# The item product and the first column group of a graph layer: two stages or one

## The edit

The item product is computed in 26 trios of 128 x 384 instead of 20 quads, in two PSUM banks instead of four. Two trios are computed ahead; the other 24 stand in TensorE's program of the first column group, one ahead of every third adjacency tile, always two trios ahead of the tile that uses it. The two-row matmul that put the bias into the bank is gone: VectorE adds the bias, from a copy in all 128 partitions, into a new buffer `h_full`, ScalarE rounds that to `h_hi`, VectorE subtracts to `h_lo`. The item features come in 13 pieces of 768 columns, between the adjacency tiles in the DMA queue, into two buffers of their own. The programs of the first group are written out on every engine; the loops cover the other four.

```diff
-QUAD = 4
-QUADS = -(-N_ITEM // (QUAD * P))
-H_BANKS = 4
-ITEM_Y = 4 * QUAD * P
-ITEM_SLOT = 2
-ITEM_PIECES = 1 + A_SLOTS - ITEM_SLOT
+TRIO = 3
+TRIOS = CHUNKS // TRIO
+TRIO_W = TRIO * P
+H_BANKS = 2
+LEAD = 2
+ITEM_SLOTS = 2
+PIECE_TRIOS = A_SLOTS // TRIO
+PIECES = TRIOS // PIECE_TRIOS
+PIECE_W = PIECE_TRIOS * TRIO_W
+REM_AT = CHUNKS - TRIO
...
+            def load_piece(piece):
+                slot = piece % ITEM_SLOTS
+                if piece >= ITEM_SLOTS:
+
+                    sp.wait_ge(h_done, PIECE_TRIOS * (piece - ITEM_SLOTS + 1))
+                sp.dma_start(items[:, slot, :], item_t[:, piece * PIECE_W:(piece + 1) * PIECE_W]).then_inc(item_loaded[slot], 16)
+
+            def load_tile(splits, tile, s):
+
+                sp.wait_ge(lo_written[s], splits)
+                sp.dma_start(a_ring[:, s, 0:GROUP_W], adj_tiles[bass.ds(tile, 1), :, 0:GROUP_W].rearrange("o p n -> (o p) n")).then_inc(a_loaded[s], 16)
+
+            def load_rem(g):
+
+                sp.wait_ge(acc_done, g * ACC_BANKS + FREE)
+                for k in range(ACC_BANKS):
+                    row = k * ROWS_BLOCK
+                    sp.dma_start(a_rem[row:row + REM, :], adj_rem[bass.ds(g * ACC_BANKS + k, 1), :, :].rearrange("o p n -> (o p) n")).then_inc(rem_loaded, 16)
+
             sp.dma_start(wi[:, :], w_item_t).then_inc(w_item_loaded, 16)
-            sp.dma_start(bi[:, :], b_item).then_inc(bias_loaded, 16)
-            for i in range(ITEM_PIECES):
-                at = 0 if i == 0 else piece_end[i - 1]
-                sp.dma_start(item_cols(at, piece_end[i] - at), item_t[:, at:piece_end[i]]).then_inc(item_loaded[i], 16)
+            sp.dma_start(items[:, 0, 0:TRIO_W], item_t[:, 0:TRIO_W]).then_inc(item_first_loaded, 16)
+            sp.dma_start(bi[:, :], b_item_rows).then_inc(bias_loaded, 16)
+            load_tile(FREE, 0, 0)
+            sp.dma_start(items[:, 0, TRIO_W:PIECE_W], item_t[:, TRIO_W:PIECE_W]).then_inc(item_loaded[0], 16)
+            load_tile(FREE, 1, 1)
+            load_piece(1)
+            for s in range(2, A_SLOTS):
+                load_tile(FREE, s, s)
+            sp.dma_start(items_rem[:, :], item_t[:, CHUNKS * P:N_ITEM]).then_inc(item_rem_loaded, 16)
             sp.dma_start(wu[:, :], w_user_t).then_inc(user_loaded, 16)
             for k in range(ACC_BANKS):
                 row = k * ROWS_BLOCK + REM
                 sp.dma_start(h_rem[row:row + 1, :], b_user).then_inc(user_loaded, 16)
                 sp.dma_start(a_rem[row:row + 1, :], ones_row).then_inc(ones_loaded, 16)
+            for turn in range(1, LOADS):
+                if turn == REM_AFTER:
+                    load_rem(0)
+                if turn + 1 < PIECES:
+                    load_piece(turn + 1)
+                for s in range(A_SLOTS):
+                    load_tile(turn + FREE, turn * A_SLOTS + s, s)
...
+            def h_round_hi(trio):
+
+                act.wait_ge(h_summed, trio + 1)
+                nc.scalar.copy(h_hi[:, trio * TRIO:(trio + 1) * TRIO, :], h_full[:, trio % H_BANKS, :, :]).then_inc(h_hi_set, 1)
...
+            def first_group():
+                h_round_hi(0)
+                for c in range(CHUNKS):
+                    round_hi(0, c)
+                    if c % TRIO == 0 and c // TRIO + 1 < TRIOS:
+                        h_round_hi(c // TRIO + 1)
+                    k, at = divmod(c - SCALAR_LOOP_AT, BODY)
+                    if 0 <= k < UNITS:
+                        layer_norm(0, k, at + SCALAR_LOOP_AT)
...
-            for q in range(QUADS):
-                full = min(QUAD, CHUNKS - q * QUAD)
-                dve.wait_ge(quad_hi, q + 1)
-                nc.vector.tensor_tensor(h_lo[:, q * QUAD:q * QUAD + full, :],
-                                        spare[q % H_BANKS][:, 0:full * HID].rearrange("p (c d) -> p c d", d=HID),
-                                        h_hi[:, q * QUAD:q * QUAD + full, :], ALU.subtract).then_inc(quad_lo, 1)
-                if q in EARLY:
...
+            def h_add_bias(trio):
+
+                dve.wait_ge(h_done, trio + 1)
+                nc.vector.tensor_tensor(h_full[:, trio % H_BANKS, :, :],
+                                        h_banks[trio % H_BANKS][:, 0:TRIO_W].rearrange("p (c d) -> p c d", d=HID),
+                                        bi[:, :].unsqueeze(1).broadcast_to([P, TRIO, HID]), ALU.add).then_inc(h_summed, 1)
+
+            def h_subtract_lo(trio):
+
+                dve.wait_ge(h_hi_set, trio + 1)
+                nc.vector.tensor_tensor(h_lo[:, trio * TRIO:(trio + 1) * TRIO, :], h_full[:, trio % H_BANKS, :, :],
+                                        h_hi[:, trio * TRIO:(trio + 1) * TRIO, :], ALU.subtract).then_inc(h_lo_set, 1)
...
+            def first_group():
+                dve.wait_ge(bias_loaded, 16)
+                h_add_bias(0)
+                h_subtract_lo(0)
+                h_add_bias(1)
+                for c in range(CHUNKS):
+                    subtract_lo(0, c)
+                    if c % TRIO == 0 and c // TRIO + 1 < TRIOS:
+                        h_subtract_lo(c // TRIO + 1)
+                    if c % TRIO == 1 and c // TRIO + LEAD < TRIOS:
+                        h_add_bias(c // TRIO + LEAD)
+                    if c == REM_AT + 1:
...
-            pe.wait_ge(w_item_loaded, 16)
-            pe.wait_ge(ones_r_set, 1)
-            pe.wait_ge(bias_set, 1)
-
-            for q in range(QUADS):
-                cols = min(N_ITEM - q * QUAD * P, QUAD * P)
-                parts = -(-cols // P)
-                pe.wait_ge(item_loaded[next(i for i in range(ITEM_PIECES) if q * QUAD * P + cols <= piece_end[i])], 16)
-                if q >= H_BANKS:
-
-                    pe.wait_ge(quad_lo, q - H_BANKS + 1)
-                bank = spare[q % H_BANKS]
-                nc.tensor.matmul(bank[:, 0:parts * HID].rearrange("p (c d) -> p c d", d=HID), ones_r[:, :],
-                                 bi_parts[:, :].unsqueeze(1).broadcast_to([2, parts, HID]),
-                                 start=True, stop=False, skip_group_check=True)
-                for m in range(parts):
-                    n = min(P, cols - m * P)
-                    at = (q * QUAD + m) * P
-                    last = nc.tensor.matmul(bank[0:n, m * HID:(m + 1) * HID], item_cols(at, n), wi[:, :],
-                                            start=False, stop=True, skip_group_check=True)
-                last.then_inc(quad_done, 1)
-
-            pe.wait_ge(quad_lo, QUADS)
-            pe.wait_ge(rem_set, ACC_BANKS)
-            pe.wait_ge(ident_set, 1)
-            pe.wait_ge(user_loaded, 16 + 16 * ACC_BANKS)
-            pe.wait_ge(ones_loaded, 16 * ACC_BANKS)
-
-
-
-            with nc.Fori(0, GROUPS, engines=[mybir.EngineType.PE], hint_back_edge=True) as g:
+            def h_trio(trio):
+                piece, part = divmod(trio, PIECE_TRIOS)
+                slot, bank = piece % ITEM_SLOTS, h_banks[trio % H_BANKS]
+                if trio == 0:
+                    pe.wait_ge(item_first_loaded, 16)
+                else:
+                    pe.wait_ge(item_loaded[slot], 16 * (piece // ITEM_SLOTS + 1))
+                if trio >= H_BANKS:
+
+                    pe.wait_ge(h_summed, trio - H_BANKS + 1)
+                for m in range(TRIO):
+                    at = part * TRIO_W + m * P
+                    last = nc.tensor.matmul(bank[:, m * HID:(m + 1) * HID], items[:, slot, at:at + P], wi[:, :],
+                                            start=(m == 0), stop=True, skip_group_check=True)
+                last.then_inc(h_done, 1)
+
+            def group(g, first):
                 for c in range(CHUNKS):
                     s, r = c % A_SLOTS, c % S_SLOTS
+                    if first and c % TRIO == 0 and c // TRIO + LEAD < TRIOS:
+                        h_trio(c // TRIO + LEAD)
+                    if first and c == REM_AT:
+                        pe.wait_ge(item_rem_loaded, 16)
+
+                        pe.wait_ge(y_holds_x, UNITS)
...
+                    if first and c % TRIO == 0:
+
+                        pe.wait_ge(h_lo_set, c // TRIO + 1)
...
+            pe.wait_ge(w_item_loaded, 16)
+            for trio in range(LEAD):
+                h_trio(trio)
+            pe.wait_ge(ident_set, 1)
+            group(0, True)
+            with nc.Fori(1, GROUPS, engines=[mybir.EngineType.PE], hint_back_edge=True) as g:
+                group(g, False)
```

More of the change, by code:

```diff
@@ L64 @@
 assert CHUNKS % S_SLOTS == 0 and CHUNKS % A_SLOTS == 0 and BODY % A_SLOTS == 0 and BODY % S_SLOTS == 0
-assert ITEM_Y + (ITEM_PIECES - 2) * PITCH < N_ITEM <= ITEM_Y + (ITEM_PIECES - 1) * PITCH
+assert CHUNKS % TRIO == 0 and BODY % TRIO == 0 and A_SLOTS % TRIO == 0 and PIECES * PIECE_TRIOS == TRIOS and PIECES == LOADS
 assert REM < ROWS_BLOCK and ACC_BANKS * ROWS_BLOCK <= P
@@ L86, with graph_layer @@
 SCALAR_LOOP_AT = 6
-EARLY = {12: 0, 15: 1}
-def graph_layer(nc, adj_tiles, adj_rem, ones_row, item_t, x_rows, w_item_t, b_item, w_user_t, b_user, out_t):
```

(102 more changed lines are left out.)

## What the kernel has to compute

```python
# x (10000, 128), adj (10000, 10000), item_feat (10000, 128), all float32
h = jnp.maximum(_layernorm(x, axis=-1), 0.0)
hi = item_feat @ W_item.T + b_item            # 10000 x 128: "the item product"
b = h @ W_user.T + b_user
return x + relu(adj @ hi + b)                  # adj @ hi: 10000 x 10000 x 128
```

## The kernel as it stood

| what | value |
|---|---|
| time, median of 3 runs | 1190.41 us (1189.63 to 1190.93) |
| span of the profiled execution | 1187.5 us |
| TensorE matmul (PE) busy | 1166.6 us, 98% |
| VectorE (DVE) busy | 963.8 us, 81% |
| ScalarE (ACT) busy | 817.3 us, 69% |
| moved by DMA | 416.32 MB, mean 351 GB/s |
| chain that ended last, share of PE | 96% |

### One profiled run, no edit

How to read it: one execution, slowest core, us unless ns; L and a number is a source line. 1 busy time by engine, 2 the same in 40 slices (tenths; PEclk the granted TensorE clock), 3 DMA queues, 4 the chain that set the end, 5 groups by cost and what they waited for, 6 DMA issues and landing times.

```text
span 1187.5 us, 15068 instructions
## 1 busy us (share of the span) xinstructions
PE 1166.6 (98%) x5098; PEld 946.6 (80%) x5098; DVE 963.8 (81%) x652; ACT 817.3 (69%) x533; POOL 20.5 (2%) x44
## 2 busy tenths in 40 slices
PE   7999999999999999999999999999999999999998
PEld 5778888887888888878888887888888878888886
DVE  1468888887889887888888887888887889888886
ACT  2368777666777776677777666777776666676764
POOL 0000000000000000000000000000000000000000
PEclk9999999999999999999999999999999999999999
DMA  6279999999999999999999999999999999999993
GB/s 255 104 307 370 365 367 361 362 395 370 347 359 374 357 369 368 389 353 377 357 371 370 370 377 375 341 360 362 373 368 370 384 356 382 366 360 369 343 388 133
DMA packets 61079, 416.32 MB, mean 351 GB/s; under 512 B 7342, under 2 KB 8440, under 8 KB 60516
## 3 DMA queue, kind: packets, MB, share of 16 engines
q1 hardware_dynamic: 58404, 406.31, 89.5%
q0 software_dynamic: 2624, 9.22, 2.3%
HBM read 410.38 MB, written 5.12 MB: 350 GB/s over the span
## 4 chain that ended last, share of the span: by engine, by line
PE 96%; issue 1%; DVE 1%; ACT 1%; DMA 0%; DVEq 0%; SPq 0%; ACTq 0%
PE acc L473 59%; PE acc L479 30%; PE spare L434 3%; PE acc L465 1%; PE spare L428 1%; DVE y L386 1%; PE spare L460 1%; PE spare L454 1%; ACT hi_ring L275 1%; DMA y<-in_item_t 0%; PE acc L487 0%; DVEq L390 0%; ACT h_rem L284 0%; DVEq L91 0%; DVEq L385 0%
## 5 line engine op out<-in xcount | busy, mean ns | idle before, releaser
L333 DVE TENSOR_TENSOR lo_ring<-a_ring,hi_ring 128x2000 fp32r<-128x2000 f32 x390 | 868.5, 2240 | 167.1 <-ACT hi_ring L275 166.3
L275 ACT CAST hi_ring<-a_ring 128x2000 fp32r<-128x2000 f32 x390 | 727.2, 1868 | 311.3 <-PE acc L479 310.9
L473 PE MATMUL acc<-hi_ring,h_lo 128*128 128x500 f32 x1560 | 432.8, 398 | 8.0 <-DVE y L386 4.4
L473 PE MATMUL acc<-hi_ring,h_hi 128*128 128x500 f32 x1560 | 420.3, 391 | 0.0
L479 PE MATMUL acc<-lo_ring,h_hi 128*128 128x500 f32 x1560 | 419.7, 391 | 0.0
L473 PEld LDWEIGHTS acc<-hi_ring,h_lo 128*128 128x128 f32 x1560 | 290.7, 188 | 81.3 <-DVE y L386 12.4
L479 PEld LDWEIGHTS acc<-lo_ring,h_hi 128*128 128x128 f32 x1560 | 294.3, 189 | 62.4
L473 PEld LDWEIGHTS acc<-hi_ring,h_hi 128*128 128x128 f32 x1560 | 293.9, 188 | 62.0
L338 DVE TENSOR_TENSOR h_lo<-spare,h_hi 128x512 fp32r<-128x512 f32 (+1 forms) x20 | 13.6, 678 | 39.5 <-ACT h_hi L285 39.5
L285 ACT CAST h_hi<-spare 128x512 fp32r<-128x512 f32 (+1 forms) x20 | 11.5, 575 | 41.4 <-PE spare L434 41.4
L434 PEld LDWEIGHTS spare<-wi,a_ring 128*128 128x128 f32 (+1 forms) x126 | 27.8, 324 | 7.1 <-issue 7.1
(11 more groups left out here) (36 smaller groups left out, 168.4 us busy)
## 6 DMA issues: line engine op xcount, KB each, us to landing
a_ring<-in_adj_tiles SPq DMA_DIRECT2D x390, 1000.0 KB, 6.5
rows<-in_x_rows POOLq DMA_DIRECT2D x20, 250.0 KB, 7.6
out_t<-y POOLq DMA_DIRECT2D x16, 250.0 KB, 5.5
a_ring<-in_item_t SPq DMA_DIRECT2D x3, 1024.0 KB, 10.4
y<-in_item_t SPq DMA_DIRECT2D x1, 1024.0 KB, 5.2
out_t<-y SPq DMA_DIRECT2D x4, 250.0 KB, 2.2
a_ring<-in_item_t SPq DMA_DIRECT2D x1, 904.0 KB, 13.8
a_rem<-in_adj_rem SPq DMA_DIRECT2D x20, 31.2 KB, 4.0
```

Source lines behind the costliest of these rows:

```text
L275: nc.scalar.copy(hi_ring[:, r, :], a_ring[:, s, 0:GROUP_W]).then_inc(hi_written, 1)
L333: nc.vector.tensor_tensor(lo_ring[:, r, :], a_ring[:, s, 0:GROUP_W], hi_ring[:, r, :], ALU.subtract).then_inc(lo_written[s], 1)
L473: nc.tensor.matmul(acc[k][:, 0:BANK_W], h_part[:, c, :], hi_ring[:, r, k * BANK_W:(k + 1) * BANK_W], start=(c == 0 and h_part is h_lo), st ...
```

## Timing with the edit

The edit saved 3.0% of the run time.

The changed kernel took 1155.12 us in the median of 4 runs (1154.12 to 1155.54), beside 1190.02 us for the kernel before (1189.57 to 1190.93). The ratio is 0.9704, with a 95% interval of 0.9690 to 0.9717: 34.9 us faster, more than twice the 15.5 us of the forecast sum. The profiled execution has a span of 1153.5 us, against 1187.5 us.

A forecast was written before the change was run, and what follows sets the result against it. TensorE was taken to bound both the opening stage and the first group; 13.4 + 34.7 + 0.5 - 64.1 = -15.5 us gave 1174.9 us, forecast as 1175 us, range 1171 to 1182.

The forecast's parts named there:

- the forecast sum: Opening and first group together: 13.4 + 34.7 + 0.5 - 64.1 = -15.5 us, giving 1174.9 us.
- both places: The opening stage up to 64.14 us and the first group, busy 60.00 of 60 us: TensorE claimed to bound each.
- 20 bias matmuls of 0.72 us, 14.4 us, would go: Opening stage: its bias matmuls vanish, 14.4 us, while its 78 item blocks of 0.50 us each only move.
- The first adjacency tile was put at 13.4 us: Start of the first group: tile 0 follows trio 2 and begins near 13.4 us instead of 64.14 us.
- The wait was the one named: Ahead of tile 0: trio 2 waits for the second item piece, 2.97 MB in all, until near 11.9 us.
- The step that failed: First group: 23 trios still to run among the tiles at 1.51 us each, 34.7 us.
- The slow first tile: First adjacency tile: 3.69 against 1.80 us, left as it is in the forecast.
- the other engines keep up: First group: VectorE, ScalarE and DMA keep pace with TensorE; the gain stays, less a microsecond or so of small waits.
- VectorE gains slack: First group: VectorE gets some 28 us, about 1.1 us for every three tiles, while TensorE gets 1.51 us.
- The 2% more bytes put down for DMA: First group: DMA moves 2% more bytes in a group that is 16% longer.
- The way to the other side: First group: 24 trios break TensorE's stream, 0.8 us each, 19 us, about 1194 us; slower by over 0.2% had chance 0.05.

## Review

### Why the prediction was wrong

The main cause of the 34.9 us: the opening of the kernel before ran at TensorE's 1.2 GHz for all its 54.2 us, held there by the two-row bias matmuls, one in each quad (four blocks of the item product). The change takes those matmuls away and puts the item product among adjacency tiles, where the clock is at 2.4 GHz. The number that shows it is the kernel before with its clock raised by 20 unused matmuls of 512 columns ahead of the first quad: 19.3 us faster by the time, 22.6 us by the span. The number that shows what held the clock down is the kernel before with the bias matmul spread over 128 rows, 126 of them zeros: 29.3 us faster, the trace's first record of the full clock coming at 13.2 us and not at 68.6.

Step by step:

- That TensorE bounds both places was right. Inside the first group it has no idle time in either kernel, and the busy time of its matmuls fell by 34.5 us (1166.6 to 1132.1) where the span fell by 34.0.
- That 20 bias matmuls of 0.72 us, 14.4 us, would go was right as a count, but they did more. With two rows in use they also stretched the item blocks behind them, and kept the clock down. In the changed kernel with a two-row matmul put back ahead of each trio, each cost 0.36 us itself and 0.19 us in the trio, and the kernel took 12.2 us more.
- The first adjacency tile was put at 13.4 us and came at 15.36. The matmuls of the third trio, which stands ahead of it, were put at 11.9 us and began at 13.74, and took 1.62 us for 1.51. The wait was the one named, the second piece of the items: it was issued at 4.23 us and took 9.4 us to land. The forecast counted 2.97 MB up to its end, in strict order; by 13.7 us some 3.9 MB had been moved (284 GB/s on average), so later transfers had shared the time. This cost 2.0 us against the forecast.
- The step that failed: 23 trios among the tiles at 1.51 us each, 34.7 us, a price taken from the opening (2.01 us for four blocks). There they take 0.67 us, 15.4 us in all. This one term is 19.3 us too large, and the forecast missed by 19.8 us (1174.9 against 1155.1). That the two are so near is in part chance: the first tile came 2.0 us late and took 0.3 us less, which leaves 17.6 us; most of the rest is 0.7 us behind the first group, a median before of 1190.0 for 1190.4, and 0.9 us between times and spans. That the blocks move into TensorE's stream and stay on the path was right; the price belonged to another clock and to blocks behind a two-row matmul. With that matmul put back in the changed kernel a trio takes 0.86 us, without it 0.67.
- The slow first tile, eight matmuls of 500 columns at 3.69 us for 1.80 in the second, was kept as a constant, and as one it held (3.33 us after). By itself it does not tell the clock of the stage ahead of it: with the 20 unused matmuls ahead the opening ran at the full clock, TensorE paused for 2.4 us behind it, the clock's record fell in the pause, and the eight again took 3.69 us. The sign was in the trace of the kernel before, in one shape that stands in both places, the weight load of 128x128:

```profile
L434 PEld LDWEIGHTS spare<-wi,a_ring 128*128 128x128 f32 x124 | 27.6, 327 | 6.9 <-issue 6.9
...
L473 PEld LDWEIGHTS acc<-hi_ring,h_hi 128*128 128x128 f32 x232 | 43.5, 188 | 9.2
```

It took 327 ns in the opening and 188 ns among the tiles (the windows are 0 to 72 and 75 to 239 us). With the clock raised ahead of the opening, and nothing else changed in the quads, it took 191 ns there.

- That the other engines keep up was right, but not that VectorE gains slack. It was given 1.1 us of work for every three tiles against 1.51 us of TensorE; TensorE got only 0.67. So VectorE lost slack: from 90 to 150 us it is busy 56.3 us (51.8 before), and TensorE still 60.00 of 60. The 2% more bytes put down for DMA were more, too: 372 GB/s over the 234.5 us of the first group against 369 over 219.1 make some 8%. Nothing waited for it inside the group.
- The way to the other side, trios that break the stream at 0.8 us each, did not happen: from 15.36 to 249.9 us TensorE's matmuls are busy 234.54 of 234.54 us.

The ledger from 64.14 us before: the first tile begins at 15.36, the trios behind it take 15.4, the leftover items 0.5, the first tile is 0.3 shorter; 15.36 + 15.4 + 0.5 - 0.3 - 64.14 = -33.2 us. The first group ends at 249.9 us in place of 283.2, 33.3 us earlier; the other 0.7 us of the 34.0 between the spans arise behind it.

The three parts do not add, since each of two lets the clock rise by itself. The bias matmuls left out of the old opening, nothing in their place, gave 31.3 us; the interleaving with the two-row matmuls kept gave 22.5 us; both gave 34.9 us. So once the clock is up, the interleaving is worth little: against the old order with 128-row bias matmuls, 1160.73 us, it is 5.6 us. There ScalarE and VectorE end the stage, with the split of the item product and with that of the first two adjacency tiles, which stands among the quads in their programs; from the first tile of the changed kernel on TensorE does not wait for them inside the group.

The Trainium skill, in "TensorE: Matmul & The Clock Gate", section "Part 1: The HAM clock gate (the "warmup" mystery)", says that half rate is the default, that activity lifts it and that idling brings it back. The trace agrees on idling: with the bias matmuls left out TensorE paused ahead of the first tile, and its clock in the window that follows is 0.57. On activity the measurement decides: matmuls without a pause for 54.2 us did not lift it here, as long as a two-row matmul stood in every quad.

What stays open: whether the clock stayed down because only two rows were in use, or because of the time that is lost around the two-row matmuls (a quad is 2.73 us with them, 2.14 with 128 rows, both at the slow rate). The runs change both together. Nor is it settled why two matmuls of 512 columns added to every quad gave 1173.0 us in one run and 1194.2 to 1202.4 in three; in the one that was traced, 1202.4 us, the clock rose only at 69.16 us.

### What to carry to other kernels

Take the price of a moved TensorE instruction at the clock of the place it goes to: compare one shape that stands in both places, a weight load if no matmul does. Wide matmuls that start slow and turn fast right behind a stage are a hint and no proof: here they did so behind a fast stage too, after a pause of 2.4 to 3.0 us. A start-up stage that never leaves the slow clock could be cured here more simply than by rebuilding the order: the narrow matmul filled with zero rows gave 29.3 of the 34.9 us, wide work for TensorE while it waits for the first data 19.3. And do not trust a clock column of 1.00 ahead of the trace's first clock record.

### What the runs showed of the hardware

- Work that does not raise the clock can hold it: the old quads stayed at 1.2 GHz for 54 us from a cold start, and at the full clock for 30 us when 20 wide matmuls had raised it first.
- A two-row matmul of 512 columns is dearer than the same over 128 rows: 0.72 against 0.43 us at the slow clock and 0.43 against 0.24 at the fast one, and the eight item instructions behind it take 2.01 against 1.71 and 1.09 against 0.89 us.
- One program can vary by 29 us on one core: the kernel with wide matmuls between its quads ran from 1173.0 to 1202.4 us with nothing changed between executions.
- A pause can undo a raised clock: with 128-row or with no bias matmuls the opening reached the full clock at 13 us, TensorE then stood idle for 2.4 and 3.0 us ahead of the first tile, the record fell again within 0.7 us of the tile's start, and the tile's first eight matmuls took 3.14 and 3.43 us for 1.8.
